# The end of a graph attention kernel: x doubled on ScalarE, and added on GpSimd in four of seven chunks

### Which function is being tuned?

```python
x, src, dst = (6250, 96), 106250 edges, sorted by dst          # 4 heads of 24
q = (x[src] @ qW).reshape(e, 4, 24); k = (x[dst] @ kW)...; v = (x[dst] @ vW)...
exp_s = jnp.exp(jnp.clip(jnp.einsum('ehd,ehd->eh', q, k), -10.0, 10.0))
norms = segment_sum(exp_s, src)[src]
w = exp_s / (norms + 1e-08)
res = segment_sum(w[:, :, None] * v, src).reshape(6250, 96)
out = layernorm(x + (x + res), axis=-1)                        # so 2x + res
```

### Which lines change?

ScalarE, behind its last tile and ahead of its first root, multiplies each loaded chunk of x by 2.0 in place (the last block of chunk 6 from `xlast`), and signals `s_twice`. GpSimd no longer waits for VectorE's addition of the chunk before. In chunks 1, 2, 4 and 5 it follows its multiplication with the addition of the doubled x, after a wait on its own semaphore `s_half_way` and on `s_twice`. VectorE adds in chunks 0, 3 and 6 alone, with a plain `tensor_tensor` in place of `scalar_tensor_tensor`.

```diff
--- before.py
+++ after.py
@@ -290,6 +290,7 @@
 
         PARTS = [(0, 1), (1, 3), (3, 5), (5, NPC)]
         HALF = 4
+        ADDED = (1, 2, 4, 5)
 
         ps_a = pb("ps_a", [P, 512], f32)
         ps_b = ps_b_m
@@ -302,6 +303,8 @@
         s_x = [sem(f"s_x{i}") for i in range(4)]
         s_xe = [sem(f"s_xe{i}") for i in range(NPC)]
         s_two = sem("s_two")
+        s_twice = sem("s_twice")
+        s_half_way = sem("s_half_way")
         s_xl = sem("s_xl")
         s_w = sem("s_w")
         s_src = [sem("s_src0"), sem("s_src1")]
@@ -513,10 +516,16 @@
             pool.wait_ge(s_bin, V0[G])
             for i in range(NPC):
                 pool.wait_ge(s_den, 1 if i == 0 else 2)
-                wait(pool, s_two, i)
                 y = acc[:, i * PC:(i + 1) * PC, 0:D].rearrange("p b (h d) -> p b h d", h=HEADS)
-                nc.gpsimd.tensor_tensor(y, y, den[:, i * PC:(i + 1) * PC, :].unsqueeze(3)
-                                        .to_broadcast([P, PC, HEADS, DH]), ALU.mult).then_inc(s_div, 1)
+                last = nc.gpsimd.tensor_tensor(y, y, den[:, i * PC:(i + 1) * PC, :].unsqueeze(3)
+                                               .to_broadcast([P, PC, HEADS, DH]), ALU.mult)
+                if i in ADDED:
+                    last.then_inc(s_half_way, 1)
+                    pool.wait_ge(s_half_way, ADDED.index(i) + 1)
+                    pool.wait_ge(s_twice, i + 1)
+                    y = acc[:, i * PC:(i + 1) * PC, 0:D]
+                    last = nc.gpsimd.tensor_tensor(y, y, xe[i], ALU.add)
+                last.then_inc(s_div, 1)
 
 
         @block.tensor
@@ -780,6 +789,13 @@
             follow(act, tiles, unit, {"lift": copy_xt, "project": project, "lower": lower, "turn": turn,
                                       **{f"tally{r}": lambda g, r=r: tally(g, r) for r in range(max(len(r) for r in ROUNDS))}})
 
+            for i in range(NPC):
+                n = PC if i < NPC - 1 else PC - 1
+                act.wait_ge(s_xe[i], 16)
+                last = nc.scalar.activation(xe[i][:, 0:n, :], xe[i][:, 0:n, :], ACT.Copy, scale=2.0)
+                if n < PC:
+                    last = nc.scalar.activation(xe[i][:, n, :], xlast[:, :], ACT.Copy, scale=2.0)
+                last.then_inc(s_twice, 1)
             act.wait_ge(s_wv, NBT)
             def root(j):
 
@@ -1225,16 +1241,12 @@
             def total(i):
 
                 y = acc[:, i * PC:(i + 1) * PC, 0:D]
-                nx = PC if i < NPC - 1 else PC - 1
-                dve.wait_ge(s_xe[i], 16)
                 dve.wait_ge(s_div, i + 1)
-                last = nc.vector.scalar_tensor_tensor(y[:, 0:nx, :], xe[i][:, 0:nx, :], 2.0, y[:, 0:nx, :],
-                                                      ALU.mult, ALU.add)
-                if nx < PC:
-                    last = nc.vector.scalar_tensor_tensor(y[:, nx, :], xlast[:, :], 2.0, y[:, nx, :],
-                                                          ALU.mult, ALU.add)
-                last.then_inc(s_two, 1)
-                dve.wait_ge(s_two, i + 1)
+                if i not in ADDED:
+                    dve.wait_ge(s_twice, i + 1)
+                    nc.vector.tensor_tensor(y, y, xe[i], ALU.add).then_inc(s_two, 1)
+                    added = sum(k not in ADDED for k in range(i + 1))
+                    dve.wait_ge(s_two, added)
                 for n in range(i * PC, (i + 1) * PC):
                     last = nc.vector.bn_stats(stats[:, n, :], acc[:, n, 0:D])
                 last.then_inc(s_bn, 1)
```

### What did one profiled run look like?

One profiled execution on the slowest core, in us unless ns is written; L12 is line 12 of the kernel. 1 busy time (PEld: TensorE's weight loads), 2 busy tenths in 40 slices (PEclk: granted clock), 3 DMA queues, 4 the chain that ended last, 5 costly groups with the idle time before them and its releaser, 6 DMA issues.

```text
span 1547.9 us, 23019 instructions
## 1 busy us (share of the span) xinstructions
PE 1007.9 (65%) x6512; PEld 906.6 (59%) x6513; DVE 1031.8 (67%) x3053; ACT 657.8 (42%) x1469; POOL 874.7 (57%) x887
## 2 busy tenths in 40 slices
PE   8843676667766777756787666787617655555570
PEld 6733665566655677656676556676517545555570
DVE  8965876876689676778676678676615644443457
ACT  7711672267522677223676221576302322222224
POOL 1154555655567655667666666666654266666632
PEclk9975788578765788665888765788755966665655
DMA  6111222222122222222222222222521022222212
GB/s 177 36 51 49 55 59 57 60 60 62 52 62 63 63 60 62 62 63 66 66 61 64 58 65 67 62 65 65 125 64 46 25 67 63 65 66 66 64 39 62
DMA packets 67241, 98.34 MB, mean 64 GB/s; under 512 B 33127, under 2 KB 53204, under 8 KB 67134
## 3 DMA queue, kind: packets, MB, share of 16 engines
q0 software_dynamic: 41040, 84.10, 20.1%
q1 hardware_dynamic: 26094, 12.94, 3.2%
HBM read 89.77 MB, written 7.22 MB: 63 GB/s over the span
## 4 chain that ended last, share of the span: by engine, by line
PE 29%; another core or an unknown queue 19%; DVE 18%; ACT 16%; issue 14%; DVEq 3%; DMA 0%; ACTq 0%; SPq 0%; POOL 0%; POOLq 0%
ACT steps_m L719 10%; PE ps_q L648 8%; PE ps_r L662 8%; PE ps_a L631 6%; DVE acc L1127 4%; ACT oneh L773 3%; ACT onehT L767 2%; PE ps_t L674 2%; DVEq L423 2%; DVE prod L1146 2%; DVE place_m L1013 1%; DVE steps_m L849 1%; PE ps_a L560 1%; DVE place_m L1017 1%
## 5 line engine op out<-in xcount | busy, mean ns | idle before, releaser
L508 POOL DMA_INDIRECT kv<-kv_table,dst_s x855 | 851.8, 996 | 592.6 <-issue 506.3
L648 PE MATMUL ps_q<-qt,onehT 128*128 x1760 | 325.7, 351 | 303.5 <-ACT onehT L767 279.3
L648 PEld LDWEIGHTS ps_q<-qt,onehT 128*128 128x128 f32 x1760 | 295.5, 257 | 334.1 <-issue 333.7
L662 PE MATMUL ps_r<-wv,oneh 128*128 128x100 f32 x1752 | 330.4, 350 | 97.2 <-issue 55.0
L662 PEld LDWEIGHTS ps_r<-wv,oneh 128*128 128x128 f32 x1752 | 305.1, 262 | 105.1 <-issue 57.3
L719 ACT ACTIVATE steps_m<-iota_f,pos_t 125x254 f16<-125x254 f32 (+4 forms) x794 | 312.5, 480 | 88.3 <-remote 70.2
L767 ACT ACTIVATE onehT<-ps_t 128x640 f32<-128x640 bf16 x176 | 123.4, 701 | 531.1 <-remote 293.0
L1127 DVE TENSOR_TENSOR acc<-acc,ps_r 128x100 f32 x876 | 220.9, 252 | 131.3 <-remote 49.7
L631 PE MATMUL ps_a<-steps_m,place_m 125*128 125x254 f16 (+4 forms) x1504 | 212.1, 300 | 47.2 <-issue 24.4
L1146 DVE TENSOR_TENSOR prod<-ps_q,kv 128x480 f32<-128x480 f32 x176 | 114.8, 652 | 160.7 <-remote 114.8
L631 PEld LDWEIGHTS ps_a<-steps_m,place_m 125*128 125x128 f16 x1504 | 177.3, 145 | 71.8 <-issue 33.2
(11 more groups left out here) (208 smaller groups left out, 602.8 us busy)
## 6 DMA issues: line engine op xcount, KB each, us to landing
kv<-kv_table,dst_s POOLq DMA_INDIRECT x855
kv_table<-kv SPq DMA_DIRECT2D x7, 672.0 KB, 3.7
acc<-in_x_dram SPq DMA_DIRECT2D x6, 336.0 KB, 8.2
steps_m<-in_x_dram SPq DMA_DIRECT2D x6, 336.0 KB
out_dram<-kv SPq DMA_DIRECT2D x6, 336.0 KB
dst_i<-in_dst_dram SPq DMA_DIRECT2D x1, 415.0 KB
src_i<-in_src_dram SPq DMA_DIRECT2D x1, 346.7 KB
acc<-in_x_dram SPq DMA_DIRECT2D x1, 288.0 KB, 4.6
```

The lines of the kernel that those rows point to most:

```text
L508: nc.gpsimd.indirect_dma_start(kv[:, nm, u, :], None, kv_dram, bass.IndirectOffsetOnAxis(ap=dst_s[:, n * U + u:n * U + u + 1], axis=0)).th ...
L648: last = nc.tensor.matmul(ps_q[nm % 2][:, u * D:(u + 1) * D], onehT[:, nm % 2, u * P:(u + 1) * P], qt[:, bass.ds(blks[u], 1), :].rearrange ...
L662: last = nc.tensor.matmul(to, oneh[:, nm % 2, u, :], wv[:, nm % 2, u, :], start=True, stop=True)
```

### What were the times without the change?

| what | value |
|---|---|
| time, median of 3 (lowest to highest) | 1555.6 us (1545.81 to 1559.46) |
| the profiled execution's own time, and its span | 1549.67 us, 1547.9 us |
| busy, share of the span: PE, VectorE, ScalarE, GpSimd | 65%, 67%, 42%, 57% |
| last addition of a tile into `acc` ends | 1517.37 us |
| GpSimd's first multiplication starts | 1518.11 us |
| VectorE's `scale_of` ends, parts 0 to 3 | 1524.85, 1530.29, 1535.66, 1539.63 us |
| variance of a part, six small VectorE operations, from first start to last end | 0.83 to 0.90 us |
| ScalarE's last block ends | 1542.35 us |
| last DMA issue on SyncE starts | 1543.49 us |

### What was predicted before the run?

The end stage was taken as bound by VectorE's chain up to part 2's shift, then ScalarE's blocks. Of 3.4 us removed, some 0.8 us would come through; with 1549.67 us profiled and median 1555.6 us, the forecast was 1553.5 us, 1546 to 1560.

### Faster or slower?

The edit hardly moved the run time (+0.5%).

| | before | changed |
|---|---|---|
| median of 42 runs | 1554.67 us | 1563.28 us |
| lowest to highest | 1537.52 to 1569.84 us | 1542.88 to 1580.91 us |
| ratio to before, 95% interval | | 1.005 [1.003, 1.0069] |
| last tile addition ends, to the end of `scale_of` of part 0 | 7.48 us | 12.76 us |
| ... of part 1 | 12.92 us | 19.45 us |

The time rose by 0.5%. The ratio leaves the slowest executions of either kernel out, so it isn't quite the quotient of the two medians. By the interval and the median of before the loss is 4.7 to 10.7 us, around 7.8 us. Executions of one kernel differ by more than that: in two executions of the changed kernel the last tile addition ended at 1539.42 and at 1502.06 us, and the profiled one took 1577.98 us, well above the median. So stages are compared here and not whole spans.

A forecast was written before the change was run, and what follows sets the result against it.

The forecast's parts named there:

- the doublings on ScalarE would be hidden: End stage, ScalarE: seven doublings and one small one, under 7.5 us from 1512.9 us, finish before they are wanted.
- the end is ScalarE's once its blocks of part 1 have begun: End stage: ScalarE needs 4.40 us for twelve blocks, then goes on without a gap, starting part 2 at about 1534.9 us.
- the sum: End stage: engine times added along the chain bring the end some 0.8 us earlier, 0.05% of the time.
- VectorE's small operations at the length they had before: VectorE behind chunk 2: variance taken at 0.85 us, inverse and shift at 0.45 us.
- GpSimd's order be the limit: Early end stage: GpSimd's multiplications and additions 1 and 2, from 1519.5 us, make chunk 2 ready at about 1525.1 us.
- each of GpSimd's four additions takes the multiplication's 1.32 us: End stage, GpSimd: four additions moved from VectorE cost about 1.32 us each, the multiplication's time.
- the strongest way to the other side: GpSimd and VectorE overlap: 2 us per GpSimd operation, chunk 2 2.5 us later, time about 2 us above before; no separate chance.

### Why the prediction missed: what was right, and the step that failed

The end stage begins when the last tile is added into `acc`. Its 49 blocks go through it in seven chunks and four parts (chunk 0; 1 and 2; 3 and 4; 5 and 6). A part's shift is the last small result that VectorE makes for it, and ScalarE can't write the part's blocks without it.

The main cause: without its wait GpSimd computes beside VectorE's additions and small statistics operations. One of those that reads two tensors from SBUF (or is the one-input scaling of the variance in SBUF), and that begins while a GpSimd instruction runs, then lasts until that instruction is over. Six operations of about 0.17 us became 1.11 to 1.57 us, and the first addition went from 0.86 to 1.96 us, together 7.95 us on the chain, ahead of a ScalarE stage that can't catch up. With the same change and each small operation reading at most one tensor from SBUF and the others from PSUM, they were back at 0.15 to 0.19 us, the end stage went from 36.8 to 30.7 us, and the ratio to the kernel before was 0.9994 [0.9968, 1.0019] instead of 1.005 [1.003, 1.0069].

Point by point:

- That the doublings on ScalarE would be hidden was right. They took 0.66 us each and ended 1.9 us ahead of VectorE's first addition. With the doublings alone, and the wait and VectorE's additions as before, the ratio was 1.0008 [0.9981, 1.0035] and the end stage 30.3 us against 30.5.
- That the end is ScalarE's once its blocks of part 1 have begun was right: the twelve blocks took 4.40 us, the next eleven and the root followed without a gap, and the 12.2 us behind part 2's shift became 12.3. It also means that next to nothing lost ahead of part 1 is won back: 0.3 of 6.5 us.
- The step that failed is the sum's use of VectorE's small operations at the length they had before: 0.85 us for a part's variance and 0.45 for inverse and shift. The forecast let GpSimd's order be the limit, with chunk 2 ready 7.7 us behind the last tile addition and 4.6 us of VectorE's work between that and part 1's shift. GpSimd had chunk 2 ready after 8.5 us, but VectorE came to it only after 12.7 us, because the addition of chunk 0, the variance of part 0 (4.5 us) and its shift (1.11 us) had been held. The work behind it took 6.8 us, with 3.2 us for the variance of part 1. Part 1's shift was forecast 0.6 us earlier than before and came 6.5 us later. The small operations had their old length because GpSimd's wait put each of its multiplications beside `bn_stats`, which it doesn't hold; at most its last 0.2 us reached into a small operation.
- That each of GpSimd's four additions takes the multiplication's 1.32 us was too low: they took 1.60 to 1.66 us, and 2.10 us where VectorE's addition had begun first. In the changed kernel this isn't what decided, since VectorE came to chunk 2 four microseconds after it was ready. But it left no gain to be had. With the small operations out of GpSimd's way the chain ran through GpSimd's series as forecast; chunk 2 was ready 0.8 us later than forecast and the altered small operations of part 1 took 0.25 us longer, so part 1's shift stood at 13.4 us, against 12.3 forecast and 12.9 in the kernel before.
- That GpSimd's and VectorE's operations would slow each other was named as the strongest way to the other side, but priced at 2 us, as a slower GpSimd. The end stage lost three times that, because what is held is mostly the shorter party. GpSimd lost 0.5 us in one addition; VectorE lost 0.9 to 1.4 us in each of six small operations. In the kernel before with only the wait taken out, GpSimd's seven multiplications still took 9.6 us in a row and the end stage grew from 30.5 to 35.4 us. So most of the loss comes from taking out the wait, and not from the additions.
- The forecast of 1553.5 us, 1546 to 1560, also leaned on three runs, with a median of 1555.6 us, and one profiled execution of 1549.67 us: it stands 2.1 us under that median, where the sum gives 0.8. The ratio stayed within 1%, which had been given 0.94, but on the slower side. The median of before was 1554.67 us over 42 runs, and the changed kernel's 1563.28 us. The ratio puts the loss at 7.8 us, 4.7 to 10.7 us, and the end stage accounts for 6.3 of them; the traces show no cause for the other 1.5 us, which lie inside the interval.

The Trainium skill, page "SBUF — State Buffer", section "Who interferes with whom", says that a VectorE instruction with two SBUF inputs contends with a GpSimd instruction that reads SBUF, that a `tensor_scalar` can too in its two-port mode, and that whichever starts first keeps the shared port for its whole instruction. The traces agree: `tensor_tensor` on 7 elements took 1.29 us from SBUF, `tensor_scalar` on 7 elements 1.24 us from SBUF (with only the wait taken out) and 0.17 us in PSUM, and GpSimd's addition 2.10 us behind a VectorE addition that began earlier. Which mode the `tensor_scalar` ran in no trace shows. By that rule `bn_stats`, with one input, goes free, and seven of them took 1.22 us with GpSimd's multiplication beside them.

### What carries over to other kernels?

Before a wait between VectorE and GpSimd is taken out, look at what it keeps apart: a wait that seems only to make one engine idle may place its work beside the other's harmless instructions. Price an overlap by the number of short VectorE operations with two SBUF inputs on the critical path, each at up to the length of GpSimd's running instruction, and not by the amount of work. Here six of the fourteen small operations of that kind up to part 1's shift were held, for 1.1 us more each. Where the overlap can't be avoided, feeding one of the two inputs from PSUM took the hold away, at the price of two more operations of 0.17 us in each part here (0.25 us more for a part's variance).

### What did the runs show of the hardware that was not expected?

- The length of a held operation is set by GpSimd's instruction and where in it the operation begins, not by its own work: 1.11 to 1.57 us for 128x7, 1.18 and 1.47 us for 128x14, beside instructions of 1.32 to 1.66 us.
- Not every operation of a row is held. At the boundary of two GpSimd instructions one small one slips through, and the next is held: with the wait taken out, part 0 had 1.20, 0.16, 1.29, 1.24, 0.15 and 1.18 us in a row. GpSimd lost little there: one of its seven multiplications took 1.94 us, beside VectorE's held addition, and the others about 1.3 us.
- GpSimd's multiplication by a reciprocal that is broadcast over 24 elements takes 1.32 us for 128x672, and its addition of a full tensor of that size 1.60 us.
- VectorE's `reciprocal`, with one SBUF input, wasn't held: on 7 elements it took 0.20 us in the changed kernel, begun 0.28 us into an addition of GpSimd's. The long one, of 168 elements, took 1.20 us beside GpSimd's first multiplication in every kernel; it began first, and the multiplication still took its 1.32 us.
